# Layer-1 recurrence: the rounds and chunk maps as products over all 128 rows

**Profile.** How to read it: one execution, slowest core, us unless ns; L and a number is a source line. 1 busy time by engine, 2 the same in 40 slices (tenths; PEclk the granted TensorE clock), 3 DMA queues, 4 the chain that set the end, 5 groups by cost and what they waited for, 6 DMA issues and landing times. The chain is left out here.

```text
span 848.8 us, 16559 instructions; the slowest of 8 cores (838.2 to 848.8 us)
## 1 busy us (share of the span) xinstructions
PE 658.8 (78%) x6372; PEld 424.0 (50%) x6372; DVE 515.5 (61%) x1692; ACT 400.0 (47%) x916; POOL 100.3 (12%) x130
## 2 busy tenths in 40 slices
PE   4958888843579999999999987686456578867884
PEld 2422222212246676766766763556445257734773
DVE  3637999996896666666666752764512455334552
ACT  1029999994334555555554540422100344333542
POOL 1300000003530000000000000001000233004220
PEclk9977776776789999999999999577555677767886
DMA  3200000000000000000000000200000100030000
GB/s 88 47 25 11 15 26 13 25 0 19 1 0 11 1 12 10 2 10 2 10 1 2 2 1 1 82 1 3 4 4 5 30 2 0 1 105 6 1 1 6
DMA packets 11629, 12.41 MB, mean 15 GB/s; under 512 B 4248, under 2 KB 8992, under 8 KB 11552
## 3 DMA queue, kind: packets, MB, share of 16 engines
q1 hardware_dynamic: 11552, 11.36, 4.8%
HBM read 11.22 MB, written 0.13 MB: 13 GB/s over the span
## 5 line engine op out<-in xcount | busy, mean ns | idle before, releaser
L892 ACT ACTIVATE prob<-prob,nmax 128x512 f32<-128x512 f32 (+7 forms) x128 | 97.7, 766 | 65.5 <-DVE nmax L821 65.5
L821 DVE CUSTOM_DVE_ANT_0 prob<-ps,pen 128x512 f32<-128x512 f32 (+7 forms) x128 | 90.6, 754 | 44.2 <-PE ps L742 44.2
L284 ACT ACTIVATE yT<-pen,cand 128x1024 bf16<-128x1024 f32 (+1 forms) x124 | 114.2, 923 | 0.8
L764 PE MATMUL ps<-ident,prob 128*128 128x128 f32 x576 | 80.5, 281 | 8.5 <-DVE pT L832 4.5
L832 DVE COPY pT<-ps 128x512 f32<-128x512 f32 (+1 forms) x104 | 66.1, 639 | 19.3 <-PE ps L764 17.7
L764 PEld LDWEIGHTS ps<-ident,prob 128*128 128x128 f32 x576 | 61.8, 142 | 25.6 <-issue 9.5
L310 DVE TENSOR_SCALAR_CACHE_REDUCE yT<-pen,cand 128x640 bf16<-128x640 f32 (+2 forms) x93 | 62.5, 697 | 0.4
L742 PE MATMUL ps<-kT,qT 64*128 64x512 f32 (+3 forms) x192 | 43.8, 580 | 20.1 <-DVE nmax L821 13.5
L558 PE MATMUL ps<-hid,pack 128*128 128x512 f32 x36 | 29.6, 916 | 25.5 <-DVE hid L469 25.4
L902 ACT ACTIVATE pT<-ps 128x512 f32<-128x512 f32 (+1 forms) x72 | 39.0, 552 | 14.0 <-PE ps L764 13.9
L1875 DVE CUSTOM_DVE_ANT_0 yT<-ps,band 128x192 f32<-128x192 f32 x48 | 17.1, 357 | 45.0 <-PE ps L1685 44.8
(11 more groups left out here) (361 smaller groups left out, 1316.2 us busy)
## 6 DMA issues: line engine op xcount, KB each, us to landing
pack<-in_packs SPq DMA_DIRECT2D x9, 256.0 KB, 2.6
wqkv<-in_wqkv SPq DMA_DIRECT2D x2, 768.0 KB, 6.7
srelu<-in_rope SPq DMA_DIRECT2D x2, 512.0 KB, 5.0
wst<-in_qkv_packs SPq DMA_DIRECT2D x4, 192.0 KB, 2.3
wqkv<-in_qkv_packs SPq DMA_DIRECT2D x4, 192.0 KB, 2.3
w<-in_w SPq DMA_DIRECT2D x2, 341.0 KB, 3.2
xp<-in_x SPq DMA_DIRECT2D x1, 512.0 KB, 3.9
wprojT<-in_wprojT SPq DMA_DIRECT2D x1, 512.0 KB
```

The source lines that it names most:

```text
L284: nc.scalar.activation(m.junk[:, joff(t):joff(t) + P * (t + 1)], m.pen[:, t, 0:P * (t + 1)], ACT.Sign, bias=m.candf[:, i:i + 1], scale=-1. ...
L764: ins = nc.tensor.transpose(o, src, m.ident[:])
L821: nc.vector.tensor_tensor_reduce(m.prob[:, n % 2 * 2 + h, at:at + w], m.psf[:, o:o + w], m.pen[:, t, 0:w], 1.0, 3.0e38, ALU.add, ALU.min, ...
L892: nc.scalar.activation(x, x, ACT.Exp, bias=m.nmax[:, q:q + 1], scale=-1.0, accum_out=m.esum[:, q:q + 1]).then_inc(probs_ready, 1)
```

**Starting point.**

| what | value |
|---|---|
| three runs | 850.17, 880.29, 891.5 us |
| profiled execution, its own time | 850.59 us |
| its span (core 2, the slowest; cores 838.2 to 848.8) | 848.8 us |
| mean granted clock, core 2 | 0.813 |
| rounds (L1131): first and last product start at | 580.2 and 645.6 us |
| rounds: records of products, on PE | 1536 |
| maps (L1172, L1174): records of products, on PE | 512 |
| PE idle before the rounds' products put down to "issue", 580 to 650 us | 17.2 us in 9 waits |
| ScalarE copy of a round out of PSUM, 128x256 | 0.38 us |
| VectorE product on 128x512 (L1459) | 0.68 us |
| one chain step to the next with little beside it (653.64 to 654.37 us) | 0.73 us |
| first chain step of the last block (add at) | 651.89 us |

**Task.**

```python
# per chunk of C tokens, per head (K = 16)
A_strict = -(einsum('bhnck,bhndk->bhncd', wk_beta, wk) * L_mask)     # strictly lower
Tmat = solve_triangular(eye - A_strict, eye, lower=True)             # inverse of the chunk
v = Tmat @ v
wk_cumdecay = Tmat @ (wk_beta * decay_exp)
def step(S, inp):                                                    # scan over the chunks
    v_new = v_i - wkc_i @ S
    o_i = rk_i * exp(dec_i)[..., None] @ S + attn @ v_new
    S_new = S * exp(dec_i[..., -1])[..., None, None] + einsum('bhck,bhcv->bhkv', wk_i * dw, v_new)
```

**Modification.** The inverses of a tile are written out as eight 128x128 matrices, one for each head, with the four chunks on the diagonal and zeros elsewhere. The round products then take 128 rows and 128 columns of weights, eight in a tile's round. The full matrices of four tiles are held at a time. Two of each four are made on VectorE and two on GpSimd (`spread_inverse`), and the parts below the diagonal on ScalarE (`below`, four calls a tile). For the maps, ScalarE makes masked copies of the keys (`keys_by_chunk`) and of the values (`um`, four calls a tile), so that one product per group of two heads covers the four chunks: eight products a tile instead of 32. The maps' PSUM and SBUF layout changes with it, and the second group's solving is spread a little differently over VectorE.

```diff
+        def spread_inverse(engine, t, ready):
+            src = of_tile(m.xt, t)
+            engine.tensor_tensor(m.xtb[t % 4], bcast(src.unsqueeze(2), P, H1, NC, C1),
+                                 bcast(m.maskx.unsqueeze(1), P, H1, NC, C1), ALU.mult).then_inc(ready, 1)
...
                 def solve_round(t, k, left, right):
                     o = round_bank(t, k)
                     for h in range(H1):
-                        for c in range(NC):
-                            ins = nc.tensor.matmul(o[CH[c], h, :], left[CH[c], t * H1 + h, :], right[CH[c], h, :],
-                                                   start=True, stop=True, tile_position=(c * C1, c * C1))
+                        ins = nc.tensor.matmul(o[:, h, :], left[t % 4][:, h, :, :].rearrange("p c i -> p (c i)"),
+                                               right[:, h, :], start=True, stop=True)
...
                     for g in range(4):
-                        for c in range(NC):
-                            o = m.ps[pair(g), c, t % 2 * 2 * C1:(t % 2 + 1) * 2 * C1]
-                            nc.tensor.matmul(o[:, 0:C1], m.uw[CH[c], 1, t, pair(g)], m.kd[CH[c], t, pair(g)],
-                                             start=True, stop=True, tile_position=(c * C1, g * C1))
-                            ins = nc.tensor.matmul(o[:, C1:2 * C1], m.kd[CH[c], t, pair(g)], m.uw[CH[c], 0, t, pair(g)],
-                                                   start=True, stop=True, tile_position=(c * C1, g * C1))
+                        nc.tensor.matmul(o[pair(g), 0, :, :], m.uw[:, 1, t, pair(g)], m.kdm[:, t % 4, :, pair(g)],
+                                         start=True, stop=True, tile_position=(0, g * C1))
+                    for g in range(4):
+                        ins = nc.tensor.matmul(o[pair(g), 1, :, :], m.kd[:, t, pair(g)], m.um[t % 2][:, :, pair(g)],
+                                               start=True, stop=True, tile_position=(0, g * C1))
...
-                def below(g):
-                    act.wait_ge(scattered, g + 1)
-                    act.wait_ge(cleared, g + 1)
-                    nc.scalar.activation(of_group(m.ek, g)[:, :, HC:C1], of_group(m.xt, g)[:, :, HC:C1], ACT.Copy,
-                                         scale=m.lowhigh[:, 0:1]).then_inc(below_ready, 1)
+                def below(t):
+                    act.wait_ge(masks_ready, 3)
+                    act.wait_ge(scattered, t // GT + 1)
+                    act.wait_ge(cleared, t % 4 + 1)
+                    if t >= 4:
+                        act.wait_ge(second_done, t - 3)
+                    for c in range(NC):
+                        ins = nc.scalar.activation(m.ekb[t % 4][:, :, c, HC:C1], of_tile(m.xt, t)[:, :, HC:C1], ACT.Copy,
+                                                   scale=m.lowc[:, c:c + 1])
+                    ins.then_inc(below_ready, 1)
+
+                def keys_by_chunk(h):
+                    act.wait_ge(kd_ready, h + 1)
+                    if h:
+                        act.wait_ge(maps_done, GT)
+                    for c in range(NC):
+                        nc.scalar.activation(m.kdm[:, :, c, :], m.kd[:, GT * h:GT * (h + 1), :], ACT.Copy,
+                                             scale=m.chunk_of[:, c:c + 1]).then_inc(kdm_ready, 1)
...
                 def take_third(t):
...
+                    if t >= 2:
+                        act.wait_ge(maps_done, t - 1)
+                    for c in range(NC):
+                        nc.scalar.activation(m.um[t % 2][:, c, :].rearrange("p (h k) -> p h k", k=K1),
+                                             round_bank(t, 2)[:, :, 0:K1], ACT.Copy,
+                                             scale=m.chunk_of[:, c:c + 1]).then_inc(um_ready, 1)
...
+                below(0)
+                below(1)
                 for t in range(0, NT, 2):
-                    if t == GT:
-                        below(1)
                     take_first(t)
                     take_first(t + 1)
+                    if t % GT == 0:
+                        keys_by_chunk(t // GT)
                     take_third(t)
                     take_third(t + 1)
+                    if t + 2 < NT:
+                        below(t + 2)
+                        below(t + 3)
...
                 scatter_inverses(0, 0)
                 scatter_inverses(0, 1)
+                inverse_blocks(0)
                 scale_keys(0)
-                upper_blocks(0)
+                inverse_blocks(1)
                 gather_systems(1)
```

More of the change, by code:

```diff
@@ L968, in delta_stage @@
     ROUND, CHAIN = [4, 5, 6], 7
-    MAPS = m.ps[:, 0:NC, :]
+    MAPS = m.ps[:, 0, :]
     READ, INTER = m.ps[:, 0:4, 0:OWN * C1], m.ps[:, 0:4, OWN * C1:2 * OWN * C1]
@@ L976, in delta_stage @@
                      "bed_ready rkd_ready wvj_ready bf_ready v_done vs_ready vb_ready gate_ready rk_turned rk_ready "
-                     "scaled_ident gathered cleared scattered below_ready xt_ready solving first_done first_ready "
+                     "scaled_ident gathered masks_ready cleared scattered below_ready spread_d spread_p kdm_ready um_ready solving first_done first_ready "
                      "second_done second_ready third_done uw_ready maps_done mt_masked mt_ready chain_done s_ready "
@@ L984, in delta_stage @@
             bed_ready, rkd_ready, wvj_ready, bf_ready, v_done, vs_ready, vb_ready, gate_ready, rk_turned, rk_ready,
-            scaled_ident, gathered, cleared, scattered, below_ready, xt_ready, solving, first_done, first_ready,
+            scaled_ident, gathered, masks_ready, cleared, scattered, below_ready, spread_d, spread_p, kdm_ready, um_ready, solving, first_done, first_ready,
             second_done, second_ready, third_done, uw_ready, maps_done, mt_masked, mt_ready, chain_done, s_ready,
@@ L1001, in chunk_map, with on_pool, inverse_ready @@
         def chunk_map(n):
-            return m.mt[:, n // NC, n % NC, 0:C1]
+            return m.mt[:, n // NC, 0, n % NC, :]
         def chunk_sum(n):
-            return m.mt[:, n // NC, n % NC, C1:2 * C1]
+            return m.mt[:, n // NC, 1, n % NC, :]
+        def on_pool(t):
+            return t % 4 >= 2
+        def spread_inverse(engine, t, ready):
+            src = of_tile(m.xt, t)
+            engine.tensor_tensor(m.xtb[t % 4], bcast(src.unsqueeze(2), P, H1, NC, C1),
+                                 bcast(m.maskx.unsqueeze(1), P, H1, NC, C1), ALU.mult).then_inc(ready, 1)
+        def inverse_ready(eng, t):
+            eng.wait_ge(spread_p if on_pool(t) else spread_d, t // 4 * 2 + t % 2 + 1)
         with nc.Block() as block:
@@ L1017, in _ @@
                 nc.gpsimd.memset(m.state[:, 0, :], 0.0).then_inc(s_ready, 1)
+                each = bcast(m.chunk_of[:].unsqueeze(2), P, NC, HC)
+                nc.gpsimd.tensor_copy(m.maskx[:, :, 0:HC], each).then_inc(masks_ready, 1)
+                nc.gpsimd.tensor_tensor(m.maskx[:, :, HC:C1], each, bcast(m.lowhigh[:, 1:2].unsqueeze(2), P, NC, HC),
+                                        ALU.mult).then_inc(masks_ready, 1)
+                nc.gpsimd.tensor_tensor(m.lowc, m.chunk_of[:], bcast(m.lowhigh[:, 0:1], P, NC), ALU.mult).then_inc(masks_ready, 1)
+                nc.gpsimd.tensor_copy(m.pmx, bcast(m.pm[:].rearrange("p (k c) -> p k c", k=2).unsqueeze(2), P, 2, NC, C1)
+                                      ).then_inc(masks_ready, 1)
+                pool.wait_ge(gram_done, NT)
+                pool.wait_ge(xr_turned, 2)
+                pool.wait_ge(rkd_ready, 1)
+                for t in range(4):
+                    nc.gpsimd.memset(m.ekb[t][:, :, :, 0:HC], 0.0).then_inc(cleared, 1)
                 pool.wait_ge(sd_ready, 1)
@@ L1030, in _ @@
                 scale_values(*halves[0])
[L1031 to L1035, removed]
+                scale_values(*halves[1])
+                for t in range(NT):
+                    if on_pool(t):
+                        pool.wait_ge(scattered, t // GT + 1)
+                        pool.wait_ge(spread_d, t // 4 * 2 + 2)
+                        if t >= 4:
+                            pool.wait_ge(third_done, t - 3)
+                        spread_inverse(nc.gpsimd, t, spread_p)
             @block.tensor
@@ L1129, in solve_round @@
                     for h in range(H1):
-                        for c in range(NC):
-                            ins = nc.tensor.matmul(o[CH[c], h, :], left[CH[c], t * H1 + h, :], right[CH[c], h, :],
-                                                   start=True, stop=True, tile_position=(c * C1, c * C1))
+                        ins = nc.tensor.matmul(o[:, h, :], left[t % 4][:, h, :, :].rearrange("p c i -> p (c i)"),
+                                               right[:, h, :], start=True, stop=True)
                     return ins
                 def first_round(t):
-                    pe.wait_ge(xt_ready, t // GT + 1)
+                    inverse_ready(pe, t)
                     pe.wait_ge(w_ready, t // GT + 1)
@@ L1144, in first_round @@
```

(68 more changed lines are left out.)

**Estimate beforehand.** TensorE was taken to set the pace from 580 to 652 us. From 850.6 us, three blocks added 3.6 and the opening 2.4, less 3 for a higher clock behind: about 853 us, range 841 to 877.

**Effect.** Change in run time: +4.6%.

The changed kernel took 889.93 us (median of 4 runs, 886.71 to 893.95). Its ratio to the kernel before is 1.0457, 95% interval 1.0424 to 1.0491: 4.6% slower. The profiled execution took 891.58 us, with a span of 889.8 us on core 5; cores 880.4 to 889.8. Some runs of the kernel before fell in the chip's slower state; the ratio leaves them out.

What follows compares the result with a forecast made beforehand.

Steps and rivals of the forecast that it cites:

- That the holes would go: In the blocks: PE records fall from about 1,150 to about 380, so the 2 us holes go, some 8 us a block.
- The price of a pass: On PE: a pass with 128x128 weights costs 0.11 us at full clock, 0.22 at half, whatever is streamed.
- The step that failed: In the blocks: the full clock mostly holds, sometimes lost at idle ends, so 19.5 us a block, +1.2 for each of three.
- The opening part: First block, ahead of the first masking: gains nothing, and delays there add 2.4 us.
- The named delays: First block: VectorE's spread delays the V products by about 1.4 us; lower blocks hold up ScalarE by about 1 us.
- The stage behind: The stage after the blocks: a higher clock there takes 3 us off.
- The strongest way to slower: Clock stays at half: blocks take 29 us and the opening block about 10 more, near 890 us.
- Slower by over 2%: Whole kernel: the outcome of being slower by over 2%, given chance 0.30.
- rounds 10.7: In a block: six rounds of sixteen passes, 1.8 us each at full clock, make 10.7 us.
- chain 2: In a block: the chain products take about 2 us.
- ends 3: In a block: exposed ends (third-round copy, four masked copies on ScalarE, masking, adding, two bare steps) take 3 us.
- The maps: In a block: the map products take about 1.7 us.

**Why the prediction was wrong: the clock of the new rounds.**

The forecast was 853 us, within 2%. The kernel took 889.93 us, 4.6% more.

**The main cause.** Each round now loads 128 columns of weights sixteen times for 32 streamed columns each, at the half clock: 3.6 us, where the old trains took about 1 us busy and 1 us of hole. With six rounds in a block that is some 9.6 us, and the three blocks of the stage became 9.3 us longer on average (83.9 us against 56.1). With the products streaming 128 columns instead of 32 and all else the same, the kernel took 857.33 us and a round 2.05 us. With half the weight columns, which leaves out half the results of each round, it took 853.9 us, a round 1.9 us still at the half clock. With the rounds alone changed it took 890.51 us, with the maps alone 844.95 us.

**That the holes would go** was right. The old trains of 32x32 products were broken by pauses of 2 us; PE's waits put down to nothing that the profile shows came to 28.0 us in 15 places from 580 to 650 us and are gone. Instruction fetches in the stage fell from 17 in 70 us to 8 in 110 us, and among the rounds of a block no gap stands between a round and the step behind it.

**The price of a pass** with 128 columns of weights, put at 0.11 us at the full clock and 0.22 at half whatever is streamed, was right: 1.9 us and 3.6 us for the sixteen passes of a round, seen in one trace, and 2.05 and 3.77 us when 128 columns were streamed. It came from a train of products that streamed only 16 columns and another that streamed 128; more than 128 was not tried.

**The step that failed** was the clock: "Dense 128-row work holds the full clock before the stage; the idle ends of each block should sometimes lose it, so I take 19.5 us a block." The blocks took 28.5, 28.6 and 26.9 us, all at 0.50. The dense work that ran at the full clock ahead of the stage streamed 128 columns a pass; the new rounds stream 32, and none of the rows that were read showed the full clock held under such products. With PE shown busy for 22.6 of 23 us the clock stayed at 0.50. With 128 columns streamed and nothing else changed it was 0.84 to 0.88 over 14 us of each block's rounds, and a block took 19.4 to 20.1 us: near the 19.5 that was forecast, but in another kernel. The Trainium skill's page "TensorE: Matmul & The Clock Gate", section "What's actually happening", says that the clock gate is set by how busy PE has recently been. The busy time that these profiles show does not tell the two runs apart: it was nearly the whole of each stretch at 0.50 and at 0.88, so by this measure the traces do not agree with it.

**The opening part** was put at 2.4 us of loss and cost 7.4 us, with its start 3.0 us later besides. The named delays were there: the products that make the values, just ahead of the rounds, waited 2.2 us for VectorE instead of 0.8, behind a spread of 1.23 us, and PE waited 1.4 us for ScalarE behind the lower blocks. What was left out was the clock. After the first wait it was 0.55 to 0.60 from 578 to 582 us, and eight of those products took 1.82 us instead of 1.06; on core 2, where the clock held there, the stage began only 0.3 us later than before. After the second wait it fell to 0.50, and the four rounds behind it cost 3.4 to 3.6 us instead of 1.8. The wait alone does not explain that fall: with 128 columns streamed PE waited 1.3 us at the same place, the clock stayed at 1.00, and the opening part took 14.8 us where it took 21.4 with 32.

**The stage behind** was to win 3 us by a higher clock, a term for which no reason was given. It won nothing: just behind the blocks the clock was 0.50, as before, and the time from the last masking to the end grew by 0.9 us, both read on core 2.

**The strongest way to slower**, half clock throughout, 29 us a block, ten more in the opening and near 890 us, is what happened, nearly to the number. Slower by over 2% was given a chance of 0.30, too little for the rows at hand: the full clock ahead of the stage was read under 128 streamed columns, and in the kernel before the stage had stayed at 0.50 from 587 us on. The 29 us is itself no clean sum. The terms given (rounds 10.7, maps 1.7, chain 2, ends 3) make 28.1 us with the rounds alone doubled and 31.8 with all products doubled; maps and chain had in effect been priced at the half clock already (0.86 us for a tile's maps and 0.26 for a step in the blocks at 0.50). So part of the match with 28.5 us is luck.

**The maps** were put at 1.7 us a block, with their masked copies among the exposed ends and no gain named for them alone. By themselves they made the kernel 0.65% faster (ratio 0.9935, interval 0.9895 to 0.9976). A block issues 192 records fewer, and PE's unexplained waits went from 28.0 us in 15 places to 18.3 in 10. With the new rounds beside them this gain was not to be seen.

**What to carry to other kernels.**

Padding small products with zeros to fill the array trades issued records for weight columns. Price a product with short streams by its weight columns: here halving them halved the round (3.6 to 1.9 us), while four times the streamed columns hardly changed it at the half clock (3.60 and 3.77 us). Price it at both clocks, and do not count on the full one because PE will have no idle time: look for rows in which it held under products of the same shape. If the small operand can be the weights and the padded one the stream, look there first; for the rounds this was not tried. Try the parts of such a change alone: here the maps streamed 128 columns over 32 columns of weights and gained 0.65%, while the rounds streamed 32 over 128 and lost 4.4%.

**What the runs showed of the hardware that was not expected.**

- Streaming four times as many columns made the kernel 33 us faster (889.93 to 857.33), with no other change. At one and the same clock the wider round was no faster (1.95 to 2.05 us against 1.9, and 3.77 against 3.6); the gain is the granted clock. PE was shown busy for nearly all of the rounds' time in both.
- The clock fell to 0.50 behind a wait of 1.4 us (586 to 588 us, PE busy for 0.94 of 2) and did not return in the next 100 us, in which products with 32 streamed columns ran in three stretches of 22 us each almost without a gap. With 128 streamed, the first round after the idle end of the first block took 3.77 us and the second 2.07. In the trace after the change itself, products with 128 streamed columns just ahead of the stage went from 1.82 us for eight passes at 578 us to 1.06 at 582.
- A VectorE add of 128x256 that takes 0.41 to 0.43 us elsewhere took 2.12 us on the chain's path while GpSimd made its spread of 128x1024. It did so once in each of the four kernels with these spreads, and not in the one with the maps alone changed (0.42 us). The trace after the change, GpSimd and then VectorE:

```profile
633.39 2.34 POOL L1012 TENSOR_TENSOR xp<-pen 128x1024 f32<-128x1024 f32 x1 [43.55 <-DVE srelu L1012]
```

```profile
633.89 2.12 DVE L1532 TENSOR_TENSOR prob<-prob 128x256 f32<-128x256 f32 x1
```

  The add ended 0.3 us after the first spread did. That the two wait for each other was not tried by itself; it cost 1.7 us once in each of them.
